# Loading the weights of a four-layer graph network as two packed arrays on one queue

**Profile.** The page is one execution under the profiler, slowest core; times in us unless marked ns, Lnnn a source line. Parts: engine busy times, 40 slices in busy tenths (PEclk is TensorE's granted clock), DMA queues, the critical chain, the costliest instruction groups (busy, mean ns, idle before and its releaser), DMA issues.

```text
span 353.3 us, 4347 instructions; the slowest of 8 cores (346.7 to 353.3 us)
## 1 busy us (share of the span) xinstructions
PE 312.1 (88%) x1537; PEld 145.7 (41%) x1537; DVE 223.5 (63%) x530; ACT 153.2 (43%) x286; POOL 43.5 (12%) x22
## 2 busy tenths in 40 slices
PE   6479899996937499999998999999889998889994
PEld 2234344444512033323332332234635777347674
DVE  1972726358649948818866983460578968687362
ACT  0222615243430025567555555765116792256370
POOL 9103999000010000000000000000030000000000
PEclk9689999996966569999999999999899999895799
DMA  6998330000079700000000000000000000000011
GB/s 178 261 269 259 125 115 0 0 2 0 16 136 119 87 3 0 0 3 0 1 3 5 13 0 1 17 15 1 2 1 0 2 0 3 0 0 2 0 32 30
DMA packets 10061, 15.01 MB, mean 43 GB/s; under 512 B 2088, under 2 KB 6184, under 8 KB 10040
## 3 DMA queue, kind: packets, MB, share of 16 engines
q1 hardware_dynamic: 7088, 12.84, 15.9%
q10 hardware_dynamic: 2856, 1.71, 1.9%
q0 software_dynamic: 96, 0.20, 0.2%
HBM read 10.63 MB, written 0.52 MB: 32 GB/s over the span
## 4 chain that ended last, share of the span: by engine, by line
PE 73%; DVE 10%; ACT 6%; issue 5%; DMA 4%; ACTq 1%; SPq 0%; DVEq 0%
PE banks L1122 11%; PE banks L968 9%; PE banks L955 8%; PE banks L957 7%; PE banks L899 7%; PE banks L839 5%; PE banks L1037 3%; PE banks L794 3%; DMA bhh_s<-in_bhh 3%; PE banks L828 3%; PE banks L1094 2%; PE banks L1042 2%; PE banks L849 2%; PE banks L851 1%; PE banks L850 1%
## 5 line engine op out<-in xcount | busy, mean ns | idle before, releaser
L703 ACT ACTIVATE work<-banks 128x512 f32<-128x512 f32 x128 | 68.0, 600 | 76.7 <-PE banks L957 76.7
L453 DVE CUSTOM_DVE_ANT_0 junk<-banks,noedge 128x1024 bf16<-128x1024 f32 x64 | 76.9, 1223 | 19.9 <-PE banks L899 17.4
L899 PE MATMUL banks<-k_rows,q_rows 96*128 96x512 bf16 x128 | 43.1, 436 | 9.1 <-DMA k_rows<-kp 5.9
L955 PE MATMUL banks<-noedge_t,identb_s 128*128 128x512 bf16 x128 | 49.1, 383 | 0.4 <-ACT work L703 0.4
L957 PE MATMUL banks<-q_rows,k_rows 99*128 99x512 bf16 x128 | 48.8, 382 | 0.0
L1122 PE MATMUL banks<-wh,work 128*128 128x129 f32 x256 | 39.1, 306 | 0.0
L1122 PEld LDWEIGHTS banks<-wh,work 128*128 128x128 f32 x256 | 34.1, 211 | 3.0 <-issue 1.2
L968 PE MATMUL banks<-work,vp 128*32 128x512 f32 x256 | 33.8, 605 | 0.0
L555 DVE SCALAR_TENSOR_TENSOR work<-banks,fcol,work 128x512 f32<-128x512 f32 x32 | 23.4, 748 | 14.3 <-PE banks L1037 14.3
L279 POOL TENSOR_SCALAR noedge_t<-stage 128x1024 bf16<-128x1024 int32 x8 | 29.0, 3629 | 22.0 <-DMA stage<-in_adj_t 21.4
L899 PEld LDWEIGHTS banks<-k_rows,q_rows 96*128 96x128 bf16 x128 | 11.5, 105 | 38.4 <-issue 18.8
(11 more groups left out here) (151 smaller groups left out, 359.8 us busy)
## 6 DMA issues: line engine op xcount, KB each, us to landing
stage<-in_adj SPq DMA_DIRECT2D x8, 512.0 KB, 6.4
stage<-in_adj_t SPq DMA_DIRECT2D x8, 512.0 KB, 5.1
q_rows<-qp SPq DMA_DIRECT2D x6, 192.0 KB, 6.6
k_rows<-kp SPq DMA_DIRECT2D x6, 192.0 KB, 12.6
xs<-in_x SPq DMA_DIRECT2D x1, 512.0 KB, 6.7
out<-ctxn SPq DMA_DIRECT2D x2, 256.0 KB, 2.4
q_rows<-qp SPq DMA_DIRECT2D x6, 64.0 KB, 2.7
xn<-ctxn SPq DMA_DIRECT2D x12, 32.0 KB, 2.0
```

Source lines behind the costliest of these rows:

```text
L453: v.tensor_tensor_reduce(junk[:, n % 2, :], two_banks(bank), noedge[:, t, :], 1.0, LOWEST, ALU.add, ALU.max, rowmax[:, hp, a * T + t:a * T ...
L703: a.activation(work[:, n % PROBS, :], psum[:, 4 + n % 3, :], ACT.Exp).then_inc(S["prob_ready"], 1)
L899: last = mm(psum[:, bank + h, :], q_rows[0:ROWS, 2 * hp + a, t * P:(t + 1) * P], k_rows[0:ROWS, 2 * hp + a, halves[h]], start=True, stop=True)
L955: mm(psum[:, 4 + n % 3, :], identb_s[:], noedge_t[:, kt, (j % 2) * HALF:(j % 2 + 1) * HALF], start=True, stop=False)
```

**Timings so far.**

| what | value |
|---|---|
| time, median of 3 runs | 353.8 us (352.06 to 354.03) |
| time (span) of the slowest core in the profiled execution | 353.3 us |
| spans of the 8 cores in it | 346.7 to 353.3 us |
| TensorE busy | 312.1 us (88%) |
| VectorE busy | 223.5 us (63%) |
| ScalarE busy | 153.2 us (43%) |
| TensorE's share of the chain that ended last | 73% |
| share of the wait for the GRU weights in that chain | 3% |

**Reference program.**

```python
h = jnp.maximum(_layernorm(x, axis=-1), 0.0)
x = x + _L0_gnn_ref(h, adj, weight, w_ih, w_hh, b_ih, b_hh)
...
def _L0_gnn_ref(x, adj, weight, w_ih, w_hh, b_ih, b_hh):
    A = (adj != 0).astype(x.dtype)
    h = x
    for i in range(3):
        m = jnp.einsum('bnd,de->bne', h, weight[i])
        aggr = jnp.einsum('bst,bsd->btd', A, m)
        h = _gru_cell(aggr, h, w_ih, w_hh, b_ih, b_hh)
    return h
```

**Modification.** All GRU weights, with the identity matrix, are laid side by side on the host in one array of 128 rows of 1286 floats, and nearly all of the later weights in one of 128 rows of 1800 floats; one later weight (gat_w) stays a load of its own. In SBUF the old names become column ranges of two tiles, and two of the later weights no longer lie in the buffer `work`. ScalarE issues no loads. SyncE issues x, the GRU pack, the eight adjacency tiles, the later weights, and the eight transposed tiles. The third adjacency tile no longer waits for gru_in.

```diff
+GRU_COLS = {"ident": P, "wih_t": 3 * D, "w0_t": LAYERS * D, "whh_t": 3 * D, "bih": 3, "bhh": 3}
+LATE_COLS = {"gat_wt": 2 * D, "gat_a": 4, "gat_arep": 4 * P, "wq": D, "wk": D, "wv": D, "wo": D, "wo_last": 2 * D,
+             "bo": D, "slot_sum": P, "tile_of_row": TH}
...
+        gru_s = sb("gru_s", [P, sum(GRU_COLS.values())])
+        late_s = sb("late_s", [P, sum(LATE_COLS.values())])
+        ident_s, wih_s, w0t_s, whh_s, bih_s, bhh_s = columns_of(gru_s, GRU_COLS)
...
-        garep_s = work[:, 0, :].rearrange("p (k c n) -> p k c n", k=2, c=2)
-        gwt_s = work[:, 1, 0:2 * D].rearrange("p (k d) -> p k d", k=2)
...
-        gru_loads = [(ident_s[:], ident), (wih_s[:], wih_t), (w0t_s[:], w0_t.rearrange("l e d -> e l d")), (whh_s[:], whh_t),
-                     (bih_s[:], bih), (bhh_s[:], bhh)]
-        late_loads = [(wq_s[:], wq), (wk_s[:], wk), (wv_s[:], wv), (gwt_s, gat_wt), (ga_s[:], gat_a), (garep_s, gat_arep),
-                      (wo_s[:], wo), (wo_last_s[:], wo_last), (bo_s[:], bo), (gw_s[:, :, 0:D], gat_w), (slotsum_s[:], slot_sum), (row_tile_s[:], tile_of_row)]
+        gru_loads = [(gru_s[:], gru_pack)]
+        late_loads = [(late_s[:], late_pack), (gw_s[:, :, 0:D], gat_w)]
...
             sp.dma_start(xs[:, :, :], x.rearrange("(t p) d -> p t d", p=P)).then_inc(x_in, 16)
+            for dst, src in gru_loads:
+                sp.dma_start(dst, src).then_inc(gru_in, 16)
             for n in range(2 * T):
                 k, t = n % STAGES, n % T
-                if n == STAGES // 2:
-
-                    sp.wait_ge(gru_in, 16 * len(gru_loads))
+                if n == T:
+                    for dst, src in late_loads:
+                        sp.dma_start(dst, src).then_inc(late_in, 16)
                 if n >= STAGES:
                     sp.wait_ge(stage_used[k], n // STAGES)
                 sp.dma_start(stage[:, k, :], (adj, adj_t)[n // T][t * P:(t + 1) * P, :]).then_inc(stage_in[k], 16)
...
-            for loads, landed in ((gru_loads, gru_in), (late_loads, late_in)):
-                for dst, src in loads:
-                    act.dma_start(dst, src).then_inc(landed, 16)
```

More of the change, by code:

```diff
@@ L50, with columns_of, build @@
 OW = 132
-def build(nc, x, adj, adj_t, nodemask, w0_t, wih_t, whh_t, bih, bhh, wq, wk, wv, wo, wo_last, bo,
-          gat_w, gat_wt, gat_a, gat_arep, ident, slot_sum, tile_of_row, out):
+GRU_COLS = {"ident": P, "wih_t": 3 * D, "w0_t": LAYERS * D, "whh_t": 3 * D, "bih": 3, "bhh": 3}
+LATE_COLS = {"gat_wt": 2 * D, "gat_a": 4, "gat_arep": 4 * P, "wq": D, "wk": D, "wv": D, "wo": D, "wo_last": 2 * D,
+             "bo": D, "slot_sum": P, "tile_of_row": TH}
+def columns_of(tile, widths):
+    at = 0
+    for width in widths.values():
+        yield tile[:, at:at + width]
+        at += width
+def build(nc, x, adj, adj_t, nodemask, gru_pack, late_pack, gat_w, out):
     with ExitStack() as ctx:
@@ L60, in sem @@
             return ctx.enter_context(nc.semaphore(name))
[L63 to L67, removed]
+        gru_s = sb("gru_s", [P, sum(GRU_COLS.values())])
+        late_s = sb("late_s", [P, sum(LATE_COLS.values())])
+        ident_s, wih_s, w0t_s, whh_s, bih_s, bhh_s = columns_of(gru_s, GRU_COLS)
+        w0t_s = w0t_s.rearrange("p (l d) -> p l d", l=LAYERS)
+        gwt_s, ga_s, garep_s, wq_s, wk_s, wv_s, wo_s, wo_last_s, bo_s, slotsum_s, row_tile_s = columns_of(late_s, LATE_COLS)
+        gwt_s = gwt_s.rearrange("p (k d) -> p k d", k=2)
+        ga_s = ga_s.rearrange("p (k c) -> p k c", k=2)
+        garep_s = garep_s.rearrange("p (k c n) -> p k c n", k=2, c=2)
+        wo_last_s = wo_last_s.rearrange("p (b d) -> p b d", b=2)
+        row_tile_s = row_tile_s[0:PARTS * TH, :]
         brz_s = sb("brz_s", [P, 3])
         nbz_s = sb("nbz_s", [P, 1])
[L70 to L75, removed]
         gw_s = sb("gw_s", [P, 2, WEXT])
-        ga_s = sb("ga_s", [P, 2, 2])
         warep_s = sb("warep_s", [P, 2, 2, P])
-        ident_s = sb("ident_s", [P, P])
         identb_s = sb("identb_s", [P, P], BF16)
-        slotsum_s = sb("slotsum_s", [P, P])
-        row_tile_s = sb("row_tile_s", [PARTS * TH, TH])
         select_s = sb("select_s", [PARTS * TH, TH, P], BF16)
@@ L1151, with side_by_side @@
     gat_a = [np.asarray(a).reshape(2, D) for a in (L2_gnn_a, L3_gnn_a)]
+    gru = {"ident": np.eye(P, dtype=f32), "wih_t": np.asarray(L0_gnn_w_ih).T,
+           "w0_t": np.asarray(L0_gnn_weight).transpose(2, 0, 1), "whh_t": np.asarray(L0_gnn_w_hh).T,
+           "bih": np.asarray(L0_gnn_b_ih).reshape(3, D).T, "bhh": np.asarray(L0_gnn_b_hh).reshape(3, D).T}
+    late = {"gat_wt": np.stack([np.asarray(L2_gnn_W).T, np.asarray(L3_gnn_W).T], axis=1),
+            "gat_a": np.stack([a.T for a in gat_a], axis=1),
+            "gat_arep": np.repeat(np.stack([a.T for a in gat_a], axis=1)[..., None], P, axis=3),
+            "wq": by_row(np.asarray(L1_gnn_Wq)), "wk": by_row(np.asarray(L1_gnn_Wk)), "wv": np.asarray(L1_gnn_Wv),
+            "wo": np.asarray(L1_gnn_Wo), "wo_last": last_rows(np.asarray(L1_gnn_Wo)),
+            "bo": np.repeat(np.asarray(L1_gnn_bo)[None, :], P, axis=0), "slot_sum": slot_sum,
+            "tile_of_row": np.concatenate([tile_of_row, np.zeros((P - PARTS * TH, TH), f32)])}
+    def side_by_side(parts, widths):
+        return np.concatenate([parts[name].reshape(P, width) for name, width in widths.items()], axis=1)
     arrays = {
@@ L1154 @@
         "nodemask": nodemask.reshape(G, T, P).transpose(0, 2, 1),
-        "w0_t": np.asarray(L0_gnn_weight).transpose(0, 2, 1), "wih_t": np.asarray(L0_gnn_w_ih).T, "whh_t": np.asarray(L0_gnn_w_hh).T,
-        "bih": np.asarray(L0_gnn_b_ih).reshape(3, D).T, "bhh": np.asarray(L0_gnn_b_hh).reshape(3, D).T,
-        "wq": by_row(np.asarray(L1_gnn_Wq)), "wk": by_row(np.asarray(L1_gnn_Wk)),
-        "wv": np.asarray(L1_gnn_Wv), "wo": np.asarray(L1_gnn_Wo), "wo_last": last_rows(np.asarray(L1_gnn_Wo)),
-        "bo": np.repeat(np.asarray(L1_gnn_bo)[None, :], P, axis=0),
+        "gru_pack": side_by_side(gru, GRU_COLS), "late_pack": side_by_side(late, LATE_COLS),
         "gat_w": np.stack([np.asarray(L2_gnn_W), np.asarray(L3_gnn_W)], axis=1),
-        "gat_wt": np.stack([np.asarray(L2_gnn_W).T, np.asarray(L3_gnn_W).T], axis=1),
-        "gat_a": np.stack([a.T for a in gat_a], axis=1),
-        "gat_arep": np.repeat(np.stack([a.T for a in gat_a], axis=1)[..., None], P, axis=3),
-        "ident": np.eye(P, dtype=f32), "slot_sum": slot_sum, "tile_of_row": tile_of_row,
     }
```

**Predicted.** The prediction took the GRU weights to hold the first 33 us; moving the first aggregation's end from 32.4 to about 26 us subtracts 6.3 us, giving 347.5 us, range 344.5 to 351.5.

**After the run.** The edit hardly moved the run time (-0.46%).

Over twelve runs of each, the changed kernel took 352.68 us (median) and the kernel before 353.79 us. The ratio is 0.9954, with a 95% interval of 0.9934 to 0.9975: by the ratio about 1.6 us faster, a quarter of the forecast 6.3 us, and outside the range. A ratio leaves out the runs in which some cores were granted a lower clock than the rest and the time came out longer, such as the profiled execution of the changed kernel, whose core 5 was granted 0.50 of the clock from 320 to 340 us and came to 357.6 us, 8 to 15 us behind the other cores.

A forecast was written before the change was run, and what follows sets the result against it.

The forecast's parts named there:

- the first aggregation end at 25.5 us by TensorE's own path: First aggregation: 6.47 us of its own from 19 us, so 25.5 us, unless the last adjacency tile comes later.
- The weights land near 7.5 us and the fold leaves the path.: GRU weight load and fold: weights land near 7.5 us instead of 13.55; the 4.20 us fold runs while VectorE normalises.
- x lands near 5 us.: Load of x, now first on the queue: lands near 5 us; its first use before was at 7.48 us.
- VectorE needs 7.04 us from first statistics to last normalised tile, so it ends near 12 us.: Normalisation on VectorE: takes 7.04 us after x lands, so ends near 12 us instead of 14.5 us.
- The gates start 1.5 us after the normalisation.: State gates after the normalisation: begin near 13.5 us instead of 20.55 us, the normalisation ending near 12 us.
- The gates take 5.40 us.: State gates before the first aggregation: take 5.40 us as in the earlier profile and end near 19 us.
- The last adjacency tile is used by 26 us.: Adjacency transfers before the first aggregation's end: 5.4 MB at 265 GB/s, last tile lands near 24 us, used by 26.
- Later weights and transposed tiles have long slack.: Loads after the adjacency tiles: later weights and transposed tiles come afterwards and have long slack; no size given.
- The rival, one queue at 157 GB/s, 358 us.: Opening transfers: one queue keeps 157 GB/s, 5.4 MB take 34 us, aggregation ends near 37, kernel about 358; slower 0.04.
- what is won ahead of the first aggregation reaches the end: From the first aggregation's end at 32.42 us TensorE carries most of the chain, so the 6.3 us should reach the end.

**Why the prediction was wrong.**

**The main cause of the small gain.** The change lets the GRU weights land early, and so takes them and their fold off the path. What it then meets is a stretch that could not move: a fill of k_rows by GpSimd, 6.92 us long, holds up VectorE's normalisation until the fill ends. Two additions over four elements, a median 0.17 us each elsewhere in the kernel, took up to 3.80 us and ended at 10.39 us on all eight cores, 0.03 us after the fill. The normalisation ended at 14.53 us as before, however early x had landed, and the first mask started at 15.51 us as before. With that fill written as half as many elements (3.51 us) the additions took 0.29 us, and the normalisation ended at 12.64 us on the mean core. That the engines wait for each other here is shown by that run; by which part of the chip, no run shows. The Trainium skill has a mechanism that fits, on its page "SBUF — State Buffer", section "Who interferes with whom": GpSimd shares a pair of SBUF ports with VectorE, a tensor_scalar of VectorE can enter a mode that takes that pair, and the one that comes second waits for the whole instruction of the first. The trace agrees in both halves: the tensor_scalar ended with the fill, while the statistics ahead of it ran beside the fill in their usual 1.65 us. Whether the additions were in that mode, no run shows.

**How much it explains.** The forecast had the first aggregation end at 25.5 us by TensorE's own path; on the mean core its result was taken up at 30.84 us, 5.3 us later. Of these, 2.5 us lie in the end of the normalisation (14.53 us instead of 12), 2.2 us between it and the gates, and 0.6 us in the gates. With the shorter fill, ScalarE's copies of the folded weights moved ahead, and ten dummy matmuls ahead of the gates, the middle of the eight cores (the median of their times in a run) took 343.2 us, against 346.5 us in the changed kernel and 348.9 us in the kernel before, all on one chip and averaged over every run. So these three hid 3.4 us. By the slowest core the kernel with all three took 0.9867 (0.9810 to 0.9924) of the time before and the changed kernel 0.9949 (0.9927 to 0.9971), a difference of 2.9 us of the missing 4.7 (6.3 forecast, 1.6 measured); but that rests on two of six runs, and in the other four the slowest core came in behind the kernel before, at 358.8 to 360.7 us. Of the 3.5 to 3.6 us by which the first aggregate then came earlier, the fill alone gave 1.8 and the other two alone 1.3; the copies and the dummy matmuls were not tested apart. By time alone the shares are not separated: with the shorter fill alone the kernel took 0.9921 of the time before and with the other two alone 0.9925, each with an interval that overlaps that of the changed kernel.

Step by step:

- *The weights land near 7.5 us and the fold leaves the path.* Right in kind: the fold ended between 10.6 and 14.1 us instead of 17.1 to 19.1 us, beside the normalisation. It began at 8.4 to 10.6 us, up to 3 us later than forecast, which cost nothing behind the pinned normalisation. Whether the packing, the one queue or the lifted hold on the third tile brought the weights early was not tested apart. This is where the measured gain comes from: the gates started at 18.20 us instead of 20.72 us on the mean core. They gave 1.05 us of it back by taking 6.03 us instead of 4.98, which leaves 1.47 us, and the time of the slowest core fell by 1.6 us.
- *x lands near 5 us.* It was first used at 4.49 to 7.46 us, 6.12 us on the mean core: right on three cores, 1 us late on one and 2 us on four, though every core issued the load at 0.73 us. Why it differs was not tested.
- *VectorE needs 7.04 us from first statistics to last normalised tile, so it ends near 12 us.* This is the step that failed. The 7.04 us were read from the kernel before as if all of it were work that starts with x. On that core 0.80 us of it was the additions, held until 10.39 us; with the shorter fill the same steps took 6.42 us on a core where x landed early. In the changed kernel they took 8.41 us on the mean core and 10.04 us where x landed first. A wait for a fixed moment does not shift with what comes before it. The trace of the kernel before had a sign of it: on four cores the normalisation ended at 14.53 us, though x was first used at 6.87 to 7.53 us.
- *The gates start 1.5 us after the normalisation.* It took 3.7 us: ScalarE makes the high half of the state, then the transposed state, and only then copies the folded weights (1.14 us), though those had been ready for 3 to 6 us.
- *The gates take 5.40 us.* They took 6.03 us on the mean core. With the fold gone from its old place TensorE idled for 3 us ahead of them, and the clock was granted at 0.50 to 0.89 on average from 15 to 20 us on the eight cores; with dummy matmuls in the gap they took 3.60 us on all cores.
- *The last adjacency tile is used by 26 us.* Its first mask started at 28.17 us, 0.4 us earlier than before. Lifting the hold on the third tile filled the four stage buffers sooner, and then the transfers fell to 104 GB/s, because a buffer comes free only when VectorE has made both masks of its tile. That was again VectorE's fixed start: with the shorter fill alone this mask started at 25.41 us.
- *Later weights and transposed tiles have long slack.* Right: no wait for them stands in the chain of the changed kernel.
- *The rival, one queue at 157 GB/s, 358 us.* It did not happen: from 5 to 15 us that queue moved 237 to 290 GB/s on the eight cores.

That what is won ahead of the first aggregation reaches the end holds for the middle core: with the three costs removed its result came 5.1 us earlier than in the kernel before, and the middle core ended 5.8 us earlier, near the forecast 6.3 us. x was first used 1.1 us later than forecast on the mean core of the changed kernel and more than 2 us later on four cores, which may cover the rest; no run tested that. Why the slowest core keeps less of the gain stays open.

**What to carry to other kernels.**

Before a stretch that starts earlier is moved as a block, look for the same end time on every core: a step that ends at one moment whatever its input did is tied to something else, here a fill on another engine. Look too for single instructions much longer than others of the same shape, since such a wait appears as duration and not as idle time. And when a wait is removed from TensorE's path, see what kept the engine busy there: the gap that is left can cost clock, and the copies queued behind other work on ScalarE become the next wait. Where the time is that of the slowest of eight cores and one core at times falls behind, read the middle core too, over every run.

**What the runs showed of the hardware.**

- Two VectorE tensor_scalar instructions over four elements lasted up to 3.80 us beside a GpSimd fill, and ended with it; beside the same fill bn_stats took 1.65 us and bn_aggr 0.63 us, as they did later in the kernel without it (1.64 and 0.62 us).
- This fill of GpSimd took its time by elements and not by bytes: the same bytes took 6.92 us as 8192 two-byte elements and 3.51 us as 4096 four-byte elements per partition.
- The load of x, first on its queue and issued at 0.73 us on every core, was first used near 4.6 us on three cores, at 6.1 us on one and near 7.3 us on four of the same execution.
- Gates of the same eight matmuls took 3.60 us behind dummy matmuls, and 5.16 to 6.75 us behind 3 us of idle time in the two profiled executions of the changed kernel. In the first of the two the clock was granted at 0.50 to 0.89 on average in the window of the idle time, where 0.50 is the lower of its two levels.
